# Last chunk of a graph kernel: the second branch's network moved between the gather's steps, the rest done by column halves

**Profile.** The page is one execution under the profiler, slowest core; times in us unless marked ns, Lnnn a source line. Parts: engine busy times, 40 slices in busy tenths (PEclk is TensorE's granted clock), DMA queues, the critical chain, the costliest instruction groups (busy, mean ns, idle before and its releaser), DMA issues.

```text
span 735.3 us, 16942 instructions
## 1 busy us (share of the span) xinstructions
PE 675.7 (92%) x7121; PEld 554.6 (75%) x7121; DVE 526.8 (72%) x875; ACT 525.8 (72%) x743; POOL 229.8 (31%) x237
## 2 busy tenths in 40 slices
PE   4537599899999999999999999999999999999994
PEld 3537599799999999999999999999984454544542
DVE  1898976998999899899899899989876011111102
ACT  1799997999989999998999898999622233222223
POOL 4000960529509427445653251441411000000000
PEclk9858899999999999999999999999999999999999
DMA  8991999907905913931950100010014103333001
GB/s 176 92 221 74 85 128 212 109 2 200 104 2 179 109 17 119 143 43 45 195 65 1 59 16 2 2 30 2 2 70 189 29 15 144 143 144 128 16 15 29
DMA packets 33062, 61.67 MB, mean 84 GB/s; under 512 B 4576, under 2 KB 26464, under 8 KB 30560
## 3 DMA queue, kind: packets, MB, share of 16 engines
q0 software_dynamic: 18432, 16.79, 24.6%
q1 hardware_dynamic: 14560, 43.85, 18.0%
HBM read 94.11 MB, written 16.84 MB: 151 GB/s over the span
## 4 chain that ended last, share of the span: by engine, by line
PE 87%; DVE 4%; issue 2%; POOL 0%; ACT 0%; DVEq 0%; ACTq 0%
PE ps L593 33%; PE ps L603 30%; PE ps L642 15%; PE ps L624 6%; PE ps L632 2%; DVE ring L1019 2%; DVE ring L1000 1%; PE ps L570 1%; DVE x2top L924 1%; PE ps L650 0%; POOL x2top L468 0%; DVE stats L1132 0%; DVE sums L1128 0%; ACT s_all L815 0%; DVE moments L1136 0%
## 5 line engine op out<-in xcount | busy, mean ns | idle before, releaser
L706 ACT ACTIVATE ring<-s_all,dbig 128x512 fp8e4<-128x512 f32 x590 | 432.7, 860 | 28.6 <-PE ps L593 27.0
L593 PE MATMUL ps<-parts,ring 128*128 128x132 f16 x4096 | 416.9, 223 | 36.3 <-DVE ring L1000 27.9
L603 PE MATMUL ps<-parts,maskT 128*128 128x260 f16 (+1 forms) x2048 | 390.1, 272 | 0.0
L593 PEld LDWEIGHTS ps<-parts,ring 128*128 128x128 fp8e4 x4096 | 325.3, 98 | 63.5 <-issue 37.2
L1019 DVE TENSOR_SCALAR ring<-s_all,dneg 128x512 uint8<-128x512 f32 x434 | 226.5, 616 | 19.3 <-PE ps L593 19.3
L603 PEld LDWEIGHTS ps<-parts,maskT 128*128 128x128 fp8e4 x2048 | 162.8, 98 | 0.0
L1000 DVE TENSOR_TENSOR ring<-ring,maskT 128x2048 int32<-128x2048 int32 x64 | 151.8, 2373 | 5.4 <-ACT ring L706 5.2
L1128 DVE TENSOR_TENSOR sums<-ps,xs 128x512 f32<-128x512 f32 x8 | 5.5, 692 | 133.2 <-PE ps L632 133.2
L642 PE MATMUL ps<-maskT,mask 128*128 128x512 fp8e4 x384 | 89.6, 387 | 0.0
L460 POOL DMA_DIRECT2D mask<-in_adj_dram x128 | 78.9, 635 | 31.0 <-DVE parts L938 18.6
L820 ACT ACTIVATE s_all<-ps,bias 128x512 f32<-128x512 f32 x48 | 33.0, 687 | 60.9 <-PE ps L624 60.9
(11 more groups left out here) (112 smaller groups left out, 354.1 us busy)
## 6 DMA issues: line engine op xcount, KB each, us to landing
mask<-in_adj_dram POOLq DMA_DIRECT2D x128, 128.0 KB, 13.7
mask_words<-maskT SPq DMA_DIRECT2D x6, 2048.0 KB, 7.5
maskT<-mask_words SPq DMA_DIRECT2D x4, 2048.0 KB, 9.1
s_all<-s_rows SPq DMA_DIRECT2D x7, 1024.0 KB, 10.4
ring<-mask_words SPq DMA_DIRECT2D x2, 2048.0 KB, 10.9
xs<-in_x_dram SPq DMA_DIRECT2D x8, 256.0 KB, 6.7
mask<-in_L_gnn_x_dram SPq DMA_DIRECT2D x4, 512.0 KB, 7.4
x_sums<-sums SPq DMA_DIRECT2D x8, 256.0 KB, 9.1
```

The costliest lines, as they stand in the source:

```text
L593: mm = pe.matmul(ps[:, bank, at:at + HB], ringf8[:, c % RING, h, cols, k], head_parts[:, c * K + k, h], start=(c == 0 and k == 0 and (h == ...
L603: mm = pe.matmul(ps[:, 2 * t + 1, HB:HB + width], maskTf8[:, par, c, cols, k], z_x2_part[:, c * K + k, r, 0:width], start=False, stop=done ...
L706: return act.activation(ringf8[:, c % RING, h, :, k], s_all[:, par, h, :], ACT.Relu, bias=dbig[:, c * K + k, h:h + 1], scale=STEP_GAIN, sa ...
```

**Starting point.**

| what | value |
|---|---|
| median of 3 runs | 736.48 us |
| the profiled execution | 737.38 us, span 735.3 us |
| PE, DVE, ACT busy over the span | 675.7, 526.8, 525.8 us |
| granted TensorE clock, last 29 of 40 slices | 9 tenths or more of full speed |
| last gather (start of its first step to start of the merge between) | 694.11 to 713.71 us |
| x2 sums of the last chunk turned | 715.50 us, for 0.60 us |
| last chunk's store, 4 transfers | 1.6 us median from issue to landing |

**Task.**

```python
x = layernorm(x + graph_attention(x, adj, W, a))        # first network, 4 heads
def branch(v, W, b, eps):                               # second network
    ax = adj @ v
    h = ax + (1 + eps) * ax
    for i in range(3):
        h = relu(h @ W[i].T + b[i])
    return h
merged = concat(branch(x, W1, b1, eps1), branch(x2, W2, b2, eps2), axis=1)
return layernorm(x + merged @ Wm.T + bm)
```

**Modification.** The loops of ScalarE, VectorE and SyncE stop one pair earlier, and the last two chunks are written out. In the last gather the previous chunk's three layers and merge come after steps 0, 2, 4 and 5 (before: 1, 3, 5 and 7); the x2 sums are turned after step 1, and the three x2 layers of the last chunk come after steps 3, 6 and 7. The x1 branch's gathered sums, layers, merge, norm and store go by halves of 256 columns: ScalarE takes the ReLU of the first half, VectorE that of the second. The x2 part of the merge is put ahead of the x1 layers 1 and 2. The first half is stored by SyncE's queue, the second by ScalarE's. New semaphores go with it (their declarations are left out here).

```diff
...
@@ -277,9 +288,13 @@
 
             for p in range(KEPT):
                 step(p, NC - KEPT + p, p)
-            with eng.Fori(0, (NC - KEPT) // 2) as i:
+            with eng.Fori(0, (NC - KEPT) // 2 - 1) as i:
                 step(i * 2 + 2, i * 2, 0)
                 step(i * 2 + 3, i * 2 + 1, 1)
+
+        last_c = NC - KEPT - 1
+        last_cols = [slice(half * CH // 2, (half + 1) * CH // 2) for half in range(2)]
+        last_k = [slice(half * K // 2, (half + 1) * K // 2) for half in range(2)]
 
         full = sums[:, :, 0:H * HB].rearrange("p t (h q g) -> p t h q g", h=H, q=4)
         az = sums[:, :, AZ:AX].rearrange("p t (h g) -> p t h g", h=H)
@@ -440,9 +455,15 @@
                 sp.dma_start(mask_v[p % 2], mask_dram[p - KEPT]).then_inc(mask_landed[p % 2], 16)
                 load_x2_sums(p - KEPT, p % 2)
                 store(p - 3, p - 3 - KEPT)
-            with sp.Fori(5, NC) as p:
-                store(p, p - KEPT)
+            store(5, 5 - KEPT)
+            store(6, 6 - KEPT)
+            sp.wait_ge(last_o_ready[0], 1)
+            for b in range(NB):
+                sp.dma_start(out_v[last_c, b][:, 0:K // 2 * F],
+                             res[b * Q:(b + 1) * Q, 2, last_k[0], :].rearrange("p k f -> p (k f)")
+                             ).then_inc(out_stored, 16)
             sp.wait_ge(out_stored, NC * 16 * NB)
+            sp.wait_ge(last_stored, 16 * NB)
 
         @block.gpsimd
         def _(pool):
@@ -639,16 +660,17 @@
 
                 for k in range(K):
                     for q in range(2):
-                        pe.matmul(ps[:, 2 * par, :], ypart[:, c, q, k, :], masks[:, c, :, k],
-                                  start=(c == 0 and k == 0 and q == 0),
-                                  stop=(c == NC - 1 and k == K - 1 and q == 1))
+                        mm = pe.matmul(ps[:, 2 * par, :], ypart[:, c, q, k, :], masks[:, c, :, k],
+                                       start=(c == 0 and k == 0 and q == 0),
+                                       stop=(c == NC - 1 and k == K - 1 and q == 1))
+                return mm
 
             def turn_x2_sums(p, par):
 
                 pe.wait_ge(x2s_landed[par], p * 8 + (16 - 8 * par))
                 for k in range(K):
                     mm = pe.transpose(ps[:, 2 * par + 1, k * P:(k + 1) * P], x2s[:, par, k, :], ident[:])
-                mm.then_inc(gin_done, 1)
+                return mm
 
             def gather(p, par, masks, landed, work, every):
 
@@ -659,7 +681,7 @@
                     add_neighbours(c, par, masks)
                     if work and c % every == every - 1:
                         work.pop(0)()
-                turn_x2_sums(p, par)
+                turn_x2_sums(p, par).then_inc(gin_done, 1)
 
 
             for p in range(KEPT):
@@ -671,13 +693,53 @@
             for p in range(KEPT):
                 wait_apart(pe, [(y_second, NC)])
                 add_neighbours(NC - 1, p, gin_masks[p])
-                turn_x2_sums(p, p)
+                turn_x2_sums(p, p).then_inc(gin_done, 1)
             gather(2, 0, gin_masks[2], (ring_landed, 16), layers(0) + layers(1), 1)
             gather(3, 1, gin_masks[3], (ring_landed, 32), layers(2), 2)
-            for p in range(4, NC):
+            for p in range(4, NC - 1):
                 gather(p, p % 2, gin_masks[p % 2], (mask_landed[p % 2], (p // 2 - 1) * 16), layers(p - 1), 2)
-            for step in layers(NC - 1):
-                step()
+
+            def last_x2_layer(l):
+                pe.wait_ge(last_x2_hid, l + 1)
+                pe.matmul(ps[:, 7, :], wt[:, L + l, :], hid[:, 6 + l % 2, :],
+                          start=True, stop=True).then_inc(last_x2_mlp, 1)
+
+            def last_layer(l):
+                for half in range(2):
+                    pe.wait_ge(last_hid[half], l + 1)
+                    pe.matmul(ps[:, 4 + half, 0:CH // 2], wt[:, l, :], hid[:, 4 + l % 2, last_cols[half]],
+                              start=True, stop=True).then_inc(last_mlp[half], 1)
+
+            def last_merge(half, q):
+                for k in range(K // 2):
+                    mm = pe.matmul(ps[:, half, k * F:(k + 1) * F],
+                                   hid[:, 4 + 2 * q + L % 2, (half * K // 2 + k) * P:(half * K // 2 + k + 1) * P],
+                                   wt[:, 2 * L + q, :], start=(k == 0 and q == 1), stop=(q == 0),
+                                   skip_group_check=True)
+                return mm
+
+            rest = layers(NC - 2)
+            between = [rest[0], None, rest[1], lambda: last_x2_layer(0), rest[2], rest[3],
+                       lambda: last_x2_layer(1), lambda: last_x2_layer(2)]
+            wait_apart(pe, [(mask_landed[1], ((NC - 1) // 2 - 1) * 16),
+                            (hid_ready, (NC - 1) * (2 * L + 2) + (2 - 2 * (2 * L + 2)))])
+            for c in range(NC):
+                mm = add_neighbours(c, 1, gin_masks[1])
+                if c == NC - 1:
+                    mm.then_inc(last_gathered, 1)
+                if c == 1:
+                    turn_x2_sums(NC - 1, 1).then_inc(last_x2_turned, 1)
+                else:
+                    between[c]()
+            last_layer(0)
+            pe.wait_ge(last_x2_hid, L + 1)
+            for half in range(2):
+                last_merge(half, 1)
+            last_layer(1)
+            last_layer(2)
+            for half in range(2):
+                pe.wait_ge(last_hid[half], L + 1)
+                last_merge(half, 0).then_inc(last_merged[half], 1)
 
         @block.scalar
         def _(act):
@@ -825,6 +887,53 @@
 
             gin_chunks(act, gin_layers)
 
+            def hidden(q):
+                wait(act, merged, NC - 2)
+                act.activation(hid[:, 2 * q, :], ps[:, q, :], ACT.Copy,
+                               scale=gain[:, q:q + 1]).then_inc(hid_ready, 1)
+
+            def layer(l):
+                for q in range(2):
+                    act.wait_ge(mlp_done, (NC - 2) * 2 * L + 2 * l + q + 1)
+                    act.activation(hid[:, 2 * q + (l + 1) % 2, :], ps[:, 4 + q, :], ACT.Relu,
+                                   bias=bias[:, q * L + l:q * L + l + 1]).then_inc(hid_ready, 1)
+
+            def last_x2_layer(l):
+                act.wait_ge(last_x2_mlp, l + 1)
+                act.activation(hid[:, 6 + (l + 1) % 2, :], ps[:, 7, :], ACT.Relu,
+                               bias=bias[:, L + l:L + l + 1]).then_inc(last_x2_hid, 1)
+
+            act.wait_ge(gin_done, NC - 1)
+            hidden(0)
+            hidden(1)
+            layer(0)
+            act.wait_ge(last_x2_turned, 1)
+            act.activation(hid[:, 6, :], ps[:, 3, :], ACT.Copy, scale=gain[:, 1:2]).then_inc(last_x2_hid, 1)
+            layer(1)
+            last_x2_layer(0)
+            layer(2)
+            act.wait_ge(o_var, NC - 1)
+            act.activation(std[:, 0:K], moments[:, :, 1], ACT.Sqrt, bias=ln_eps[:, 0:1]).then_inc(o_std, 1)
+            last_x2_layer(1)
+            last_x2_layer(2)
+            act.wait_ge(last_gathered, 1)
+            for half in range(2):
+                act.activation(hid[:, 4, last_cols[half]], ps[:, 2, last_cols[half]], ACT.Copy,
+                               scale=gain[:, 0:1]).then_inc(last_hid[half], 1)
+            for l in range(L):
+                act.wait_ge(last_mlp[0], l + 1)
+                act.activation(hid[:, 4 + (l + 1) % 2, last_cols[0]], ps[:, 4, 0:CH // 2], ACT.Relu,
+                               bias=bias[:, l:l + 1]).then_inc(last_hid[0], 1)
+            for half in range(2):
+                act.wait_ge(last_var[half], 1)
+                act.activation(std[:, last_k[half]], moments[:, last_k[half], 1], ACT.Sqrt,
+                               bias=ln_eps[:, 0:1]).then_inc(last_std[half], 1)
+            act.wait_ge(last_o_ready[1], 1)
+            for b in range(NB):
+                act.dma_start(out_v[last_c, b][:, K // 2 * F:K * F],
+                              res[b * Q:(b + 1) * Q, 2, last_k[1], :].rearrange("p k f -> p (k f)")
+                              ).then_inc(last_stored, 16)
+
         @block.vector
         def _(dve):
             links = [0]
@@ -1145,6 +1254,36 @@
                 last.then_inc(o_ready, 1)
 
             gin_chunks(dve, finish)
+            finish(NC - 2, NC - 2 - KEPT, 0)
+            links[0] += 2 * (NC - 1)
+            dve.wait_ge(chain, links[0])
+
+            for l in range(L):
+                dve.wait_ge(last_mlp[1], l + 1)
+                dve.tensor_scalar(hid[:, 4 + (l + 1) % 2, last_cols[1]], ps[:, 5, 0:CH // 2],
+                                  bias[:, l:l + 1], 0.0, ALU.add, ALU.max).then_inc(last_hid[1], 1)
+            cen, o = res[:, 0], res[:, 2]
+            dve.wait_ge(o_ready, NC - 1)
+            for half in range(2):
+                ks = last_k[half]
+                dve.wait_ge(last_merged[half], 1)
+                link(dve.tensor_tensor(cen[:, ks, :], ps[:, half, 0:K // 2 * F].rearrange(
```

(27 more changed lines are left out.)

**Effect.** The kernel needs nearly the same time, 0.31% less.

The changed kernel's median is 735.70 us (20 runs, 733.98 to 736.77) against 737.14 us for the kernel before in the same job (20 runs, 735.77 to 740.77). The ratio is 0.9969, with a 95% interval of 0.9957 to 0.9981: 0.31% faster, about 2.3 us, between 1.4 and 3.2 us. The runs of the kernel before fall into two groups: twelve of these 20 took 735.77 to 737.91 us (median 736.6) and eight took 738.76 us or more (median 739.8). The experiments come back to that.

A forecast was written before the change was run, and what follows sets the result against it. TensorE bounds the kernel through the last gather, then a ScalarE, TensorE, VectorE chain; only the last 22 us can change. TensorE ends near 727.2 us, last row near 731.2, store perhaps 0.2 less: 0.6 us less, 735.9 us, range 734.6 to 737.1.

The forecast's parts named there:

- The head: Last gather to TensorE's end: 2.81 us wait and half of 5.79 us layers go; TensorE ends near 727.2 us, before 727.53.
- The sum up to 720.3 us: Last x2 layer's end in the last gather: 694.1 + 13.8 (steps) + 5.6 + 1.95 + 0.6 + 2.8 + 1.4.
- The stall behind step 0: In the last gather, TensorE waits about 1.4 us because the previous chunk's first layer comes before its sums are copied.
- VectorE and the store: After TensorE's end: last normed row near 731.2 us instead of 731.6; half-size second store saves perhaps 0.2 us.
- The other side: Tail: half-size operations cost nearly whole, written-out code makes engines wait; 738.1 us; slower by over 0.2% had chance 0.07.

The follow-up runs named there:

- two kernels with whole columns: Changed kernel with the last chunk's x1 work in 512 columns, one store queue: 737.95 us; the same with x2 layers also behind the gather: 734.83 us.
- the one with the longer wait: Kernel before with only the turning of the last chunk's x2 sums moved behind the last gather's first step: 737.61 us, ratio 1.0006.

**Why the prediction came near the time and undersized the gain.**

**The main cause.** The changed kernel is faster because the previous chunk's merge stands after step 5 of the last gather and no longer after its last step. That merge feeds VectorE's statistics and a square root on ScalarE, and ScalarE makes that root before it copies the gathered sums. Before, this chain ran behind the gather and TensorE waited 2.81 us; now the root is over at 717.24 us, before the gather ends. With the merge put back after the last step, and the last two x2 layers one step earlier for it, the kernel took 737.64 us, 1.9 us more than the change and 0.8 us more than the shorter runs of the kernel before; two of its twelve runs were long ones at a lower clock, and the other ten have a median of 737.5 us. With the early schedule alone, without x2 layers in the gather and without halves, it took 734.83 us (735.70 with the whole change), and its last stage (from the start of the last gather to the end of the span) took 38.7 us: the early schedule alone brings at least the whole gain. It also has the x2 sums turned and copied inside the gather. The turning is not where the gain is: the kernel before with only this turning moved ahead took 737.61 us, against 736.64 us without it in the same job. The early copy of the x2 sums has no run of its own, but it was no part of the 2.81 us: in the kernel before it was the second of two copies that ended at 719.44 us, and TensorE's first layer started at 718.91 us.

**Two parts of the measured gain.** The kernel before has shorter runs (twelve of 20, median 736.6 us) and longer ones (eight, median 739.8 us). Against the shorter ones the change gains 0.9 us. The rest of the 2.3 us in the ratio, about 1.3 us (8 of 20 runs times 3.3 us), is that the changed kernel has no long run. In a trace of such a long run the granted clock is 0.62 and 0.53 right behind the 2.81 us wait and the six layer matmuls take 7.19 us instead of 5.79. So removing the wait probably brings both parts; that it brings the second is likely and not proven. With the wait filled by three matmuls whose results nobody reads, none of 11 runs was a long one; of the kernel before 4 of 21 were, in the same job. The Trainium skill, TensorE: Matmul & The Clock Gate, section "What's actually happening", gives the two clocks as 1.2 GHz when idle and 2.4 GHz when busy. The 0.50 of full speed that stood for 3 us in the kernel with the late merge is the lower one.

**The two other parts of the change largely cancel.** The x2 layers inside the gather delay it by 0.86 us each, and behind the gather they had cost nothing: there an x1 layer of 512 columns takes 1.90 us alone (matmul, then ReLU), and a layer of both branches 1.90 us too, since the x2 matmul runs while the x1 ReLU does. Moving them into the gather lengthened the last stage from 38.7 to 41.8 us with whole columns, and from 37.7 to 39.4 with halves. The halves win back 2.5 us of it: 1.4 us in the lone x1 chain, where a layer takes 1.27 us (724.15 to 725.42 us in the trace after), 0.9 us in VectorE's steps, and the rest ahead of the first layer. With the x2 layers put back behind the gather the changed kernel took 734.15 us instead of 735.70.

**The time.** 735.9 us was forecast with a range of 734.6 to 737.1, and 735.70 us measured. That the time came so close is in part luck. In the traces the change is worth 1.8 us, and 0.6 us was forecast: an error of 1.2 us. The forecast started from 736.48 us, the median of three runs that were all of the shorter kind, while the trace from which the steps were read belongs to a run of 737.38 us. A chance of 0.70 was given to a change within 0.2% and 0.23 to more; the ratio says 0.31%, 2.3 us (1.4 to 3.2).

**The head.** It was said that the 2.81 us wait goes away and that its gain is almost wholly paid back by x2 matmuls, a stall and a ReLU ahead of the copies. The mechanism was right, its size was not. TensorE was to end at 727.2 us and ended at 726.59, 0.9 us before the old 727.53 instead of 0.3. The first x1 half was put at 721.8 us and came at 721.13; from there to TensorE's end 5.4 us were forecast and 5.46 measured. Of the 0.67 us, 0.31 lies ahead of the end of the last x2 layer (719.99 us, not 720.3) and 0.36 behind it, where the last ReLU took the 0.69 us that were said and the first half's copy added only 0.37. The sum up to 720.3 us came so near because errors cancel: eight steps take 14.5 us from start to start and not 13.8, and the layers (5.25 us, not 5.6), the merge, the turning and the stall were all priced too high. The stall behind step 0 was priced at 1.4 us and stands in the trace as 1.04 us; with that layer put one step later the last stage was 1.3 us shorter.

**VectorE and the store.** Twice as many dependent steps were expected to leave the last row at 731.2 us; it came at 729.97. From TensorE's end to the last row it takes 3.38 us instead of 4.08, not 4.0 as forecast. This is the largest single term that was mis-sized. The first half's add starts at 726.24 us, 0.35 us before TensorE ends, and VectorE fills what were its waits with the other half: the second add starts (727.38 us) before the first half's root does (727.50). The end behind the last row shrank by 0.16 us, as forecast (0.2). That needs the second queue: with both half stores on one, the kernel took 736.72 us, 1.0 us more, because the first four issues take 1.7 us. The Trainium skill, DMA: Bandwidth & Descriptors, section "Issuing engines are not separate DMA queues", says that issuing from several engines saves only the sequencer's time for issuing. The trace agrees: on one queue the second half's issues begin 1.07 us behind its last row, and on two 0.04 us, which is the 1.0 us.

**What was not thought of.** The forecast knew nothing of the longer runs of the kernel before, 36 of 94 in four jobs. Against the shorter runs alone the change's gain of 0.9 us is not far from the 0.6 us that were forecast; why it is less than the 1.8 us by which the last stage is shorter between the two traces is open.

**The other side.** The way in which the kernel could have come out slower was that half-size operations cost nearly as much as whole ones, and that written-out code makes engines wait. The first is half true: a ReLU of 256 columns took 0.48 us, one of 512 took 0.69, and the last stage is still 2.5 us shorter with halves than with whole columns. For the second there is a sign. In the two kernels with whole columns VectorE's first written-out add started 0.49 us behind the merge, where the same add in the loop of the kernel before started 0.17 us behind it. In the kernel with halves and the x2 layers behind the gather, the first of VectorE's written-out ReLUs started 0.46 us behind its matmul and the second 0.03. That it is the loading of code is not shown; in the changed kernel such a late start (722.73 us, 0.47 behind the matmul) was not on the path that ended last.

**Open.** It is open why the last gather starts up to 2.2 us earlier or later from one trace to another, which is more than most of these effects. The traces differ ahead of 160 us, where the granted clock is below full (0.77 to 0.84 from 80 to 100 us); from 160 to 690 us it is full in all of them.

**What to carry to other kernels.**

Ask of work that is to be moved off the end whether it costs anything there: a matmul that runs in the wait for another branch's ReLU is free, and put ahead of a stage that TensorE fills it costs its full time. In an engine that takes its work in order, look for what stands ahead of the first instruction of the tail; here a square root of the chunk before, whose input could be made two steps earlier, was worth 1.9 us, while the halves brought 1.0 us beside the x2 work and 2.5 us where the x1 chain was alone. Halves pay most where one chain of two engines is alone, and the split store paid only with a second queue: on one queue its end behind the last row took 4.5 us, unsplit 3.7.

**What the runs showed of the hardware that was not expected.**

- A wait of TensorE of 2.81 us, behind a long stretch at full clock, was followed by full clock in one trace and by one half (1.2 GHz) in another of the same kernel, where it cost 1.4 us. The two other traces that show a fall have it behind waits of 2.99 and 3.25 us, with 3 us or more at about 0.50. Behind waits of 1.14 and 1.35 us the clock stayed at full.
- In the kernel before, a mean granted clock of 0.967 to 0.969 instead of 0.972 over the whole span marked runs about 3 us longer. In other kernels it did not: 0.968 and 0.969 also stand beside times of the usual length, since the mean takes in the end of the span, where TensorE has nothing left to do and the clock is 0.50.
- VectorE's first add in the written-out last chunk started 0.49 us behind the merge with whole columns (728.35 to 728.84 us), 0.40 us of it an "issue" piece of the chain that nothing in the profile explains. The length of its wait before is not the reason: in the kernel before and in the one with the longer wait, behind waits of 7.96 and 10.52 us, the looped add started 0.17 us behind the merge.
